# A state-space scan layer: blocks of 8 channels by 16 states become blocks of 32 channels by 4 states

### What does this kernel compute?

```python
z = layernorm(x)
u = silu(conv3(z, conv_w))                         # three taps along the sequence
B, C = split(u @ W_bc + b_bc)                      # 16 columns each
dt = softplus((u @ W_dt + b_dt) @ W_dtp + b_dtp)   # one value for each channel
# for each channel d and state n, along the sequence:
#   h[t] = exp(A[d, n] * dt[t, d]) * h[t - 1] + B[t, n] * dt[t, d] * z[t, d]
#   y[t, d] = sum over n of C[t, n] * h[t]
x = x + y + z * Dcoeff
h = gelu(layernorm(x, g1, b1) @ quant(w1).T + bias1)
out = x + layernorm(h, g2, b2) @ quant(w2).T + bias2
```

### What does the change do?

A block becomes 32 channels by 4 states (`GROUPS = 4`, `REP = 32`). The split into bf16 parts and its three helpers go away (`hi_part` and `mid_part` on ScalarE, `residue` and `low_part` on GpSimd), as do the 32 bf16 matmuls of a chunk. Four DMAs of a chunk copy `dt` and `dt*z` in float32 to `rep` with each row written to four partitions. TensorE makes B for four blocks at a time in PSUM, with a float32 matmul (`fill_B`), and VectorE's `drive_block` adds B's bias and multiplies by `rep` in one operation, from PSUM and SBUF. C is copied to SBUF, stored in device memory and loaded again for all partitions. Drives and scans are issued as drive, drive, scan, scan.

```diff
 # sync engine
-                    spread_states(0, B_rep[:, qh], s_b)
-                    stack_part(0, s_hi)
-                    wait(sp, s_gated, h.times(PAIRS, -PAIRS))
-                    spread_states(NSTATE, C_rep[:, qh], s_c)
+                def spread_dt():
+                    wait(sp, s_state, h.times(BLOCKS, -BLOCKS))
+                    wait(sp, s_dtx, h.times(1, 1))
+                    for g in range(GROUPS):
+                        rows = drive_in[REP * g:REP * g + REP].rearrange("p a t -> p (a t)")
+                        sp.dma_start(rep[:, qh, g].rearrange("p a t -> p (a t)"),
+                                     rows.unsqueeze(1).broadcast_to([REP, GROUPS, 2 * CHUNK])
+                                     ).then_inc(s_rep[qh], 16)
+                def spread_C():
+                    wait(sp, s_cstored, h.times(16, 16))
+                    rows = c_dram[qh].rearrange("(n m) t -> n (m t)", n=GROUPS)
+                    sp.dma_start(C_rep[:, qh].rearrange("p m t -> p (m t)"),
+                                 rows.unsqueeze(0).broadcast_to([REP, GROUPS, SUB * CHUNK])).then_inc(s_c, 16)
...
 # GpSimd
-                    g.tensor_tensor(rest[:, :, :], drive_in[:, :, :], parts[:, 0], ALU.subtract).then_inc(s_rest, 1)
-                    g.tensor_tensor(parts[:, 2], rest[:, :, :], parts[:, 1], ALU.subtract).then_inc(s_lo, 1)
...
 # ScalarE
-                    wait(act, s_dps, m.times(BLOCKS, k + 1))
+                    if k == 0:
+                        wait(act, s_rep[m.base % 2], m.halves(16 * GROUPS, 16 * GROUPS))
-                    a.activation(starts(decay[:, k % DECAYS]), starts(dt_ps[:, :]), ACT.Exp,
+                    a.activation(starts(decay[:, k % DECAYS]), starts(rep[:, m.base % 2, k % GROUPS, 0]), ACT.Exp,
...
 # VectorE
-                    wait(dve, s_xps, m.times(BLOCKS, k + 1))
+                    n = k // GROUPS
+                    wait(dve, s_state, m.times(BLOCKS, k + 1 - DRIVE_BANKS))
+                    if k % GROUPS == 0:
+                        wait(dve, s_bps, m.times(SUB, n + 1))
                     if k == 0:
-                        wait(dve, s_b, m.times(16, 16))
-                    v.tensor_tensor(driven[drive_bank(k)][:, :], driven[drive_bank(k)][:, :], B_rep[:, m.base % 2],
-                                    ALU.mult).then_inc(s_driven, 1)
+                        wait(dve, s_rep[m.base % 2], m.halves(16 * GROUPS, 16 * GROUPS))
+                    v.scalar_tensor_tensor(driven[drive_bank(k)][:, :], B_ps[n % 2][:, :], col("bB")[:, n:n + 1],
+                                           rep[:, m.base % 2, k % GROUPS, 1],
+                                           ALU.add, ALU.mult).then_inc(s_driven, 1)
...
-                    if live(s, SCAN):
-                        if k < BLOCKS - 1:
-                            drive_block(s, k + 1)
+                    if live(s, SCAN) and k % 2 == 0:
+                        drive_block(s, k)
+                        drive_block(s, k + 1)
                     between(2 * k)
                     if live(s, SCAN):
                         scan_block(k)
...
 # TensorE
-                    mm(dt_ps[:, :], spread[0:96, k // QUAD], stacked[0:96, m.base % 2, k % QUAD, 0],
-                       start=True, stop=True).then_inc(s_dps, 1)
-                    mm(driven[drive_bank(k)][:, :], spread[0:96, k // QUAD], stacked[0:96, q, k % QUAD, 1],
-                       start=True, stop=True).then_inc(s_xps, 1)
+                    mm(B_ps[n % 2][:, :], w_B[:, n].rearrange("p c n -> p (c n)"), u[:, m.base % 2],
+                       start=True, stop=True).then_inc(s_bps, 1)
```

More of the change, by code:

```diff
@@ L33 @@
 NSTATE = 16
-DSUB = P // NSTATE
 CHUNK = 512
@@ L38 @@
 QUAD = 4
-BLOCKS = P // DSUB
+BLOCKS = 16
 PAIRS = BLOCKS // 2
@@ L43 @@
 HC = HID // P
-PARTS = 3
-DRIVE_BANKS = 3
+DRIVE_BANKS = 2
 DECAYS = 8
+GROUPS = 4
+SUB = NSTATE // GROUPS
+REP = P // GROUPS
 DECAY_AT = (-1, -1, 0, 1, 2, 2, 3, 4, 5, 6, 7, 7, 8, 9, 10, 11)
@@ L58 @@
 HIDDEN_BANK = (2, 0, 1, 2)
-PE_AT = dict(second=(1, 2, 2, 3), quad2=0, BC=2, quad3=3, sums=(4, 5), skip=6, yT=9, zT=8, quad0=7,
+PE_AT = dict(second=(1, 2, 2, 3), quad2=0, C=2, quad3=3, sums=(4, 5), skip=6, yT=9, zT=8, quad0=7,
              sumsT=11, conv=(9, 10, 11), first=(11, 11, 12, 13), quad1=14, pre=14, zzT=15, ffn=15)
-ACT_AT = dict(exp_pre=1, ln_pre=1, zzT=0, square0=2, BC=3, square1=2, hi=5, y=4, ffnT=6, sums=7,
-              mid=9, zT=8, tables=11, pre=15)
+ACT_AT = dict(exp_pre=1, ln_pre=1, zzT=0, square0=2, C=3, square1=2, y=4, ffnT=6, sums=7,
+              zT=8, tables=11, pre=15)
 DVE_AT = dict(norm_stats=0, dt_parts=1, residual=8, tail_stats=9, result=15)
-POOL_AT = dict(z=1, zz=5, residual_const=1, residue=1, low_part=2, rstd_back=4, rstd_tail=5)
-PE_START = dict(PE_AT, BC=1, zT=11, conv=(11, 12, 12), pre=15)
-ACT_START = dict(ACT_AT, BC=2, hi=2, mid=7, zT=5, tables=10)
+POOL_AT = dict(z=1, zz=5, residual_const=1, rstd_back=4, rstd_tail=5)
+PE_START = dict(PE_AT, C=1, zT=11, conv=(11, 12, 12), pre=15)
+ACT_START = dict(ACT_AT, C=2, zT=5, tables=10)
 DVE_START = dict(DVE_AT, dt_parts=2)
@@ L79 @@
 _at = 0
-for _name, _n in (("conv", 3), ("bBC", 1), ("bdtp", 1), ("D", 1), ("g1", 1), ("lb1", 1),
-                  ("b1", HC), ("g2", HC), ("lb2", HC), ("Alog", BLOCKS),
+for _name, _n in (("conv", 3), ("bC", 1), ("bdtp", 1), ("D", 1), ("g1", 1), ("lb1", 1),
+                  ("b1", HC), ("g2", HC), ("lb2", HC), ("Alog", BLOCKS), ("bB", SUB),
                   ("wBC", 2 * NSTATE), ("w1T", HID), ("w2T", HID)):
@@ L89, in drive_bank @@
 def drive_bank(k):
[L92 to L99, removed]
+    return k % DRIVE_BANKS
 class Item:
@@ L150, in preln_ssm_ffn @@
         minus_half = sb("minus_half", [P, TT])
-        spread = sb("spread", [P, ROUNDS_I, P], BF16)
-        gather = sb("gather", [P, ROUNDS_I, 32])
+        gather = sb("gather", [P, REP])
+        w_B = sb("w_B", [P, SUB, REP, GROUPS])
         diag_conv = sb("diag_conv", [P, 3, P])
@@ L180, in preln_ssm_ffn @@
         zT = sb("zT", [P, 2, NB, SEQ + 2])
[L181 to L184, removed]
+        u = sb("u", [P, 2, CHUNK])
+        c_rows = sb("c_rows", [NSTATE, CHUNK])
+        C_rep = sb("C_rep", [P, 2, SUB, CHUNK])
         relu_pre = sb("relu_pre", [P, CHUNK])
@@ L188, in preln_ssm_ffn @@
         drive_in = sb("drive_in", [P, 2, CHUNK])
-        rest = sb("rest", [P, 2, CHUNK])
-        parts = sb("parts", [P, PARTS, 2, CHUNK], BF16)
-        stacked = sb("stacked", [P, 2, QUAD, 2, CHUNK], BF16)
+        rep = sb("rep", [P, 2, GROUPS, 2, CHUNK])
         decay = sb("decay", [P, DECAYS, CHUNK])
@@ L213, in preln_ssm_ffn @@
         lb2m = hid_sq[:, 0].rearrange("p (c n) -> p c n", c=HC)
-        dt_ps = pb("dt_ps")
+        c_dram = nc.dram_tensor("c_dram", (2, NSTATE, CHUNK), F32, kind="Internal").ap()
+        B_ps = [pb("B_ps0"), pb("B_ps1")]
         driven = [pb(f"driven{n}") for n in range(DRIVE_BANKS)]
@@ L228, in preln_ssm_ffn @@
         s_out = [sem("out_stored0"), sem("out_stored1")]
-        s_stack = [sem("stacked0"), sem("stacked1")]
+        s_rep = [sem("rep_loaded0"), sem("rep_loaded1")]
         s_fstat, s_frstd, s_z = sem("front_stats"), sem("front_rstd"), sem("z_ready")
@@ L232, in preln_ssm_ffn @@
         s_ztps, s_zt, s_conv, s_u = sem("zT_psum"), sem("zT_ready"), sem("conv_psum"), sem("u_ready")
-        s_preps, s_bcps = sem("pre_psum"), sem("BC_psum")
+        s_preps, s_cps = sem("pre_psum"), sem("C_psum")
         s_abs, s_exp, s_ln = sem("abs_ready"), sem("exp_ready"), sem("ln_ready")
-        s_bc, s_b, s_c = sem("BC_ready"), sem("B_spread"), sem("C_spread")
+        s_crow, s_cstored, s_c = sem("C_ready"), sem("C_stored"), sem("C_spread")
         s_dt, s_dtx = sem("dt_ready"), sem("dtx_ready")
-        s_hi, s_mid, s_rest, s_lo = sem("hi_ready"), sem("mid_ready"), sem("rest_ready"), sem("lo_ready")
-        s_dps, s_xps = sem("dt_spread"), sem("dtx_spread")
+        s_bps = sem("B_psum")
         s_decay, s_driven, s_state = sem("decay_ready"), sem("driven_ready"), sem("state_ready")
@@ L316, in step, with store_C @@
                 qh = h.base % 2
[L318 to L327, removed]
+                def store_C():
+                    wait(sp, s_gated, h.times(PAIRS, -PAIRS))
+                    wait(sp, s_crow, h.times(1, 1))
+                    sp.dma_start(c_dram[qh], c_rows[:, :]).then_inc(s_cstored, 16)
+                def spread_C():
[11 more added lines that the diff above has]
+                                     ).then_inc(s_rep[qh], 16)
                 if live(s, FRONT) and not at_start(s, -FRONT):
@@ L331, in step @@
                 if live(s, COEF):
-                    wait(sp, s_driven, h.times(BLOCKS, -BLOCKS))
-                    wait(sp, s_bc, h.times(1, 1))
-                    spread_states(0, B_rep[:, qh], s_b)
-                    stack_part(0, s_hi)
-                    wait(sp, s_gated, h.times(PAIRS, -PAIRS))
```

(111 more changed lines are left out.)

### What did one profiled run look like?

One profiled execution on the slowest core, in us unless ns is written; L12 is line 12 of the kernel. 1 busy time (PEld: TensorE's weight loads), 2 busy tenths in 40 slices (PEclk: granted clock), 3 DMA queues, 4 the chain that ended last, 5 costly groups with the idle time before them and its releaser, 6 DMA issues.

```text
span 710.6 us, 8965 instructions
## 1 busy us (share of the span) xinstructions
PE 547.4 (77%) x2080; PEld 187.1 (26%) x2080; DVE 632.0 (89%) x1076; ACT 431.3 (61%) x610; POOL 513.0 (72%) x465
## 2 busy tenths in 40 slices
PE   1848666869796978879696969879796969878795
PEld 1302121222232223222222323222222323222232
DVE  6328897999999999999999999999999999999822
ACT  0545572658585775658575775767585776646343
POOL 5367696686869697786869697786868697786731
PEclk9956895989899998989998998999898999879898
DMA  2224141322214040323214040323214040310101
GB/s 61 33 56 67 38 78 27 44 60 40 66 18 102 4 93 23 48 70 44 74 23 95 6 93 19 54 64 44 74 27 92 7 95 2 54 51 0 45 16 30
DMA packets 39497, 34.39 MB, mean 48 GB/s; under 512 B 4521, under 2 KB 29106, under 8 KB 39474
## 3 DMA queue, kind: packets, MB, share of 16 engines
q1 hardware_dynamic: 39474, 34.14, 24.3%
HBM read 8.96 MB, written 4.19 MB: 19 GB/s over the span
## 4 chain that ended last, share of the span: by engine, by line
DVE 43%; issue 24%; PE 21%; POOL 5%; ACT 3%; DVEq 2%; SPq 1%; DMA 1%; POOLq 0%; ACTq 0%
DVE state L735 12%; DVE driven L727 11%; DVE mom_b L746 8%; PE side L962 4%; PE y_ps L911 3%; PE side L981 3%; PE driven L904 2%; PE dt_ps L899 2%; PE side L936 2%; DVE mom_t L803 2%; POOL gated L473 2%; DVE stats_b L790 2%; PE side L969 2%; POOL z L409 2%; DVE stats_f L768 1%
## 5 line engine op out<-in xcount | busy, mean ns | idle before, releaser
L473 POOL TENSOR_TENSOR gated<-state,C_rep 128x1024 f32<-128x1024 f32 x128 | 300.7, 2359 | 66.4 <-DVE state L735 66.0
L735 DVE TENSOR_TENSOR_SCAN state<-decay,driven 128x512 f32<-128x512 f32 x256 | 307.8, 1208 | 0.0
L520 ACT ACTIVATE decay<-dt_ps,neg_a 128x510 f32<-128x510 f32 x256 | 175.2, 684 | 120.7 <-PE dt_ps L899 119.3
L727 DVE TENSOR_TENSOR driven<-driven,B_rep 128x512 f32<-128x512 f32 x256 | 174.0, 680 | 35.0 <-PE driven L904 34.9
L904 PE MATMUL driven<-stacked,spread 96*128 96x512 bf16 x256 | 108.1, 422 | 38.0 <-DVE state L735 37.9
L899 PE MATMUL dt_ps<-stacked,spread 96*128 96x512 bf16 x256 | 103.3, 403 | 41.4 <-ACT decay L520 30.7
L962 PE MATMUL side<-zzT,w1g 128*128 128x512 f32 x128 | 92.6, 822 | 47.5 <-DVE mom_t L801 47.5
L580 ACT ACTIVATE hid<-side,bias 128x512 f32<-128x512 f32 x64 | 43.9, 687 | 87.0 <-PE side L962 86.8
L911 PE MATMUL y_ps<-gated,gather 128*32 128x512 f32 x512 | 74.2, 655 | 7.9 <-POOL gated L473 7.9
L399 POOL TENSOR_TENSOR rstd_f<-mom_f,minus_half 128x4 f32<-128x4 f32 x16 | 16.2, 1011 | 88.4 <-DVE mom_f L754 81.8
L899 PEld LDWEIGHTS dt_ps<-stacked,spread 96*128 96x128 bf16 x256 | 25.0, 98 | 181.2 <-ACT decay L520 137.6
(11 more groups left out here) (121 smaller groups left out, 679.8 us busy)
## 6 DMA issues: line engine op xcount, KB each, us to landing
stacked<-parts SPq DMA_DIRECT2D x192, 64.0 KB, 2.0
xf<-x SPq DMA_DIRECT2D x16, 256.0 KB, 2.9
B_rep<-bc SPq DMA_DIRECT2D x16, 256.0 KB, 4.4
C_rep<-bc SPq DMA_DIRECT2D x16, 256.0 KB, 4.4
xb<-x SPq DMA_DIRECT2D x16, 256.0 KB, 3.0
out<-ob SPq DMA_DIRECT2D x16, 256.0 KB, 3.0
consts<-cols SPq DMA_DIRECT2D x1, 512.0 KB
consts<-cols SPq DMA_DIRECT2D x1, 34.0 KB
```

The lines of the kernel that those rows point to most:

```text
L473: g.tensor_tensor(gated[:, pair // 2, 2 * (pair % 2):2 * (pair % 2) + 2, :], state[:, pair % 4, :, :], C_rep[:, q, :].unsqueeze(1).broadca ...
L520: a.activation(starts(decay[:, k % DECAYS]), starts(dt_ps[:, :]), ACT.Exp, scale=neg_a[:, k:k + 1]).then_inc(s_decay, 1)
L727: v.tensor_tensor(driven[drive_bank(k)][:, :], driven[drive_bank(k)][:, :], B_rep[:, m.base % 2], ALU.mult).then_inc(s_driven, 1)
L735: v.tensor_tensor_scan(state[:, (k // 2) % 4, k % 2], decay[:, k % DECAYS], driven[drive_bank(k)][:, :], 0.0, ALU.mult, ALU.add).then_inc( ...
```

### How long did it take before?

| what | value |
|---|---|
| time, median of 3 runs | 712.01 us (710.14 to 714.39) |
| profiled execution | 712.44 us, its span 710.6 us |
| VectorE busy (DVE) | 632.0 us, 89% of the span |
| VectorE busy from 270 to 360 us | 88.41 us of 90 |
| GpSimd busy (POOL) | 513.0 us, 72% |
| TensorE matmul busy (PE) | 547.4 us, 77%; mean granted clock 0.896 |
| ScalarE busy (ACT) | 431.3 us, 61% |
| DMA queue that moves the data | 34.14 MB, 24.3% of the time of 16 engines |
| longest wait of VectorE | 15.5 us for `driven` from TensorE, at the first block |

### What happened to the run time?

Faster: a run takes 9.4% less time than it did.

The changed kernel takes 645.46 us (644.27 to 645.53, 4 runs) beside 711.55 us for the kernel before (710.14 to 714.39, 4 runs): a ratio of 0.9063, 95% interval 0.9032 to 0.9093. The profiled execution took 644.27 us, with a span of 642.5 us (68.1 us shorter) and a mean granted clock of 0.877.

The account below looks back on a forecast made before the run. The prediction took VectorE to set the pace, busy for 88.41 of 90 us. Its terms were 712 - 42 (mom_b) + 17 (dearer drive) - 12 (drives' waits) = 675 us, range 648 to 705 us in 8 cases of 10.

Parts of the forecast that it names:

- mom_b should wait about 1 us: VectorE's four-column layer-norm operation, held during GpSimd's run: 2.6 us less in each of 16 chunks, 42 us.
- The later stall of mom_t I leave as it is: VectorE's wait at the second layer norm's sums: taken as unchanged, no saving counted.
- Most of it is the filling of the pipeline: Drives' 35 us of waiting for TensorE, mostly start-up, where a 2 MB copy now stands: 12 us saved.
- The drive's price: VectorE's drive with a third operand: 60 to 70 ns more on each of 256 drives, 15 to 18 us added.
- The feared slow copying: About 3.8 MB copied per chunk: hidden at 19 us a step; at half the rate, 38 us, time about 740 us.

### Why was the prediction too small?

The kernel became faster by 66.1 us (711.55 to 645.46 us), and the forecast was 37 us. **The main cause was the one forecast: VectorE was held by GpSimd.** In the kernel before, the first operation of `mom_b` (sums for a layer norm, on 128x4 numbers) took 3634 ns on average against some 150 for its neighbours; in a step of the trace it ran from 381.50 to 386.05 us and ended with GpSimd's back-to-back run of work, at 386.03. The change takes two subtractions of 2.13 us out of that run. In the kernel before, with those two subtractions alone cut to a few columns, the time fell to 665.2 us, 46.8 us below its 712.05. In the changed kernel, with two subtractions of that shape put back on GpSimd, it rose by 46.2 us to 691.6; with one, by 21.7 us to 667.2. What failed is the size of three terms: this wait (42 us forecast, 52.7 measured), the wait at `mom_t`, which was put at nothing (9.2 measured), and the waits of the drives and what feeds them (12 forecast, 23.4 measured).

Over the whole span of the two traces VectorE's account is, in us:

| what VectorE spent time on | before | after | difference | forecast |
|---|---|---|---|---|
| first operation of `mom_b` | 58.1 | 5.4 | -52.7 | -42 |
| held operation of `mom_t` | 22.4 | 13.2 | -9.2 | 0 |
| waits of the drives (TensorE, then the copy), of `drive_in` (`dt` and `dt*z`) and of the input load | 42.0 | 18.6 | -23.4 | -12 |
| third operand of the drive, 256 x (745 - 680 ns) | | | +16.6 | +17 |
| sum | | | -68.7 | -37 |

The spans differ by 68.1 us, so these four rows are nearly all of it. (The third row is 35.0 + 6.9 + 0.1 before and 13.4 + 1.7 + 3.5 after.) By stretches, 24.8 of the 68.1 us lie ahead of the first `ob`, the first chunk's output (at 201.0 us before, at 176.2 after), 39.1 in the ten steady steps behind it and 4.2 at the end. Point by point:

- "mom_b should wait about 1 us": the mechanism was right, the term too small by 10.7 us. It allowed 2.6 us a step for two operations that take 4.26 us; in the ten steady steps the wait fell from 4.52 to 0.42 us, nearly by the whole of them. GpSimd had caught up almost wholly: 335 ns are left on average, of which about 150 is the operation itself (its two neighbours of the same shape take 153 and 154 ns).
- "The later stall of mom_t I leave as it is": this step failed. It was argued only from when GpSimd starts its next product; it overlooked that, of the pair of drives that now stands ahead of `mom_t`, one more runs while GpSimd works. In the kernel before with only the order changed to drive, drive, scan, scan, `mom_t` fell from 22.4 to 14.7 us and the waits for TensorE by 9.1 us; the time fell by no more than 10.1 us, to 701.9, as VectorE reached `mom_b` earlier and was held there 3.0 us longer.
- "Most of it is the filling of the pipeline, where a 2 MB copy now stands; I count 12 us": this step failed too. Of the 34.9 us in which drives waited for TensorE, 15.5 came at the first block, where 13.4 us of waiting for the copy now stand. The other 19.4 us were 24 later waits (10.7 us in the first steps, half a microsecond in each steady step, 3.4 us in the last ones), and those all vanished. The filling itself became shorter as well: the first drive starts at 38.91 us instead of 47.12. One part is seen on GpSimd, which built the old spreading matrix (3.54 us) ahead of the first normalised chunk, in order of time before:

```profile
9.12 3.54 POOL L374 TENSOR_SCALAR_AFFINE_SELECT spread<-spread 96x512 bf16<-96x512 bf16 x3
12.77 3.85 POOL L409 TENSOR_SCALAR z<-xf,rstd_f,shift_f 128x128 f32<-128x128 f32 x4
```

  and after, where `z` is ready at 11.48 us instead of 16.62 (it also took 1.74 us instead of 3.85; before, it ran beside VectorE's scaling of the weights, from 11.77 us on):

```profile
9.15 0.49 POOL L364 TENSOR_SCALAR_AFFINE_SELECT gather<-gather 128x32 f32<-128x32 f32 x2
9.74 1.74 POOL L386 TENSOR_SCALAR z<-xf,rstd_f,shift_f 128x128 f32<-128x128 f32 x4
```

  From the end of the second `drive_in` to the first drive it takes 14.7 us after (24.19 to 38.91) and 17.1 us before (30.04 to 47.12): the copy of 2 MB is no slower than three rounds of splitting and stacking.
- The drive's price, 60 to 70 ns each, was right (65 ns). Its weight in the time is smaller than its sum: with a two-operand drive in the changed kernel, which leaves out B's bias, the time fell by 10.1 us to 635.3 and not by 16.6, since a faster VectorE arrives earlier at operations that GpSimd still holds (of 0.97 us gained in a steady step it lost 0.49 there).
- The feared slow copying did not come. The queue moved 64.02 MB in 42.5% of the time of 16 engines, which is 234 GB/s against some 200 before; after the start no drive is seen waiting for it.

What each cause is worth by itself does not add up exactly, as an operation that is held absorbs what others gain or lose ahead of it. GpSimd's shorter run (46.8 us alone) and the order of drives and scans (10.1 us alone) leave 9.2 of the 66.1 us to the earlier start and the rest of TensorE's waits, less the dearer drive. This remainder was read from the traces and not isolated: the changed kernel's span is 20.3 us shorter than that of the kernel before with the subtractions cut, and 17.0 of these lie ahead of the first `ob` (193.2 against 176.2 us), only 2.8 in the ten steady steps behind it. So GpSimd's run alone gave 36.3 of the 39.1 us that the ten steady steps lost, and most of what comes on top is the start.

### What carries over to other kernels?

When the engine that sets the pace is 98% busy, look for small operations whose mean is many times that of their neighbours of the same shape: a held instruction is booked as busy, and what holds it can be an engine that nobody counts as a bottleneck. If such an operation ends with another engine's unbroken run, shorten that run ahead of it or move the operation behind the run's next gap (which no run here tried); here a GpSimd operation that moved the run's end by 1.85 us cost 1.85 us of every steady step. And a saving ahead of such a place is partly lost in it (0.49 of 0.97 us here), so predict the arrival, not only the work.

### What did the runs show of the hardware?

VectorE's held operation (the first of `mom_b`, 128x4 numbers, both inputs in SBUF) was mostly not let in between two GpSimd instructions. In the step of the kernel before it waited from 381.50 to 386.05 us, over the end of one GpSimd instruction and the whole of two more. The first of these is

```profile
379.28 2.36 POOL L473 TENSOR_TENSOR gated<-state,C_rep 128x1024 f32<-128x1024 f32 x1
```

Each starts slightly before the trace ends the one ahead of it (379.28 + 2.36 = 381.64, the next at 381.59; 381.59 + 2.13 = 383.72, the next at 383.68), and the wait ended only with the first gap. It was no semaphore: in the program this operation waits for VectorE's own statistics alone. With one and two subtractions put back it again ended with the run, at 355.05 and 369.86 us (2.37 and 4.20 us long). There are exceptions. In one step of the kernel before with only the order of drives and scans changed, the first operation got through at such a seam (0.21 us, at 140.16 us), and the third was held instead, for 2.32 us. At the start of the changed kernel VectorE's two `drive_in` operations took turns with GpSimd's four `z` operations: 0.78 and 0.82 us instead of 0.69, while two of the `z` took 0.87 us instead of 0.44. What decides between the two was not tested.

In the steps, only operations with both inputs in SBUF were seen held (`mom_b`, `mom_t` and, once, `drive_in` with 2.74 us). The drives of the kernel before, with one input in PSUM, took 0.67 to 0.69 us each beside the same GpSimd run. The Trainium skill, "SBUF — State Buffer", section "Who interferes with whom", says just this: a VectorE instruction with two SBUF inputs contends with a GpSimd instruction that reads SBUF, one with at most one SBUF input does not, unless it runs in a two-port mode. The traces agree, with 4.55 us against 0.68 us. In the set-up of the kernel before, one operation with a single SBUF tensor and a scalar (`hid`, 128x512) took 1.17 us beside GpSimd, and its twin behind it 0.48 us; in which mode it ran no run here shows. The Trainium skill's section "SBUF: two separate sides" on the same page says that whichever starts first keeps the shared ports for its whole instruction while the other is blocked. If VectorE had come next by that, `mom_b` would have waited until 381.64 us; it waited 4.4 us longer.

A third operand, a scalar for each partition, added a nearly fixed 62 to 65 ns to an operation on 512 columns (745 against 683 and 680 ns), about what it cost at 128 columns (342 against 282 ns).
